# A four-layer gated cross-attention network on one core: matmuls that nobody reads in front of each norm's transposes

## The chip, the cores and the metric

The kernel is one program on one core of a Trainium2 chip. A core has TensorE (PE, its weight loads are shown as PEld), VectorE (DVE), ScalarE (ACT), GpSimd (POOL) and SyncE (SP), which here only issues DMA transfers. Each engine runs its own list of instructions and waits on semaphores. The metric is the device time of one execution in microseconds (us). Lower is better.

## The reference

Eight steps are applied to `x`, 2048 tokens of 128 features (8 sequences of 256). Each step normalises `x` over its features, does something with the normalised tokens, and adds the gated result to `x`.

```python
def _layernorm(x, axis=-1, eps=1e-05):
    m = jnp.mean(x, axis=axis, keepdims=True)
    v = jnp.var(x, axis=axis, keepdims=True)
    return (x - m) / jnp.sqrt(v + eps)

x = x + tanh(g_xattn[0]) * L0_xattn(_layernorm(x), ctx, ctx, ...)   # 8 heads of 2 features, in groups
x = x + tanh(g_ffn[0])   * L0_ffn(_layernorm(x), ...)               # 8 experts, top 2, capacity 256
x = x + tanh(g_xattn[1]) * L1_xattn(_layernorm(x), ctx, ctx, ...)   # 16 heads of 64
x = x + tanh(g_ffn[1])   * L1_ffn(_layernorm(x), ...)               # int8 product
x = x + tanh(g_xattn[2]) * L2_xattn(_layernorm(x), ctx, ctx, ...)   # 16 heads of 8, biased by position
x = x + tanh(g_ffn[2])   * L2_ffn(_layernorm(x), ...)               # 15 experts, top 3, and a shared one
x = x + tanh(g_xattn[3]) * L3_xattn(_layernorm(x), ctx, ctx, ...)   # 16 heads of 8, masked
x = x + tanh(g_ffn[3])   * L3_ffn(_layernorm(x), ...)               # ternary weights
```

## The kernel before

The tokens stay in SBUF as `res.X`, 16 tiles of 128 tokens by 128 features in float32. The eight steps run one behind the other, as a row of blocks. At the end of a block all engines meet at a barrier, and the next block begins on all of them at about the same time. Within a block each engine has its own function, and the order of its instructions is the order in which they are written.

Each step begins with a block of `norm_phase`; the eight are called n0 to n7. The statistics of the tiles (`res.mv`) have been made by the step before. In the block DVE adds epsilon (line 166), ACT takes the root (line 197), and DVE turns the root into its reciprocal with one Newton step (lines 168 to 176). Then the 16 tiles are normalised into `res.xn`: three tiles of each chunk of four by DVE (line 181), the fourth by POOL (line 190). In n0, n1, n2, n4, n5 and n6 (`transposed=True`) PE turns each chunk as soon as its four tiles are there: four transposes into one of two PSUM tiles `psT` (line 218), which ACT copies into `res.xnT` (line 201). Chunk c needs the copy of chunk c-2 to be done, as there are two PSUM tiles. Until the first chunk is there, PE has nothing to do in this block.

In n1 PE also has the router's work: behind the transposes of chunk c come the logits of chunk c-1 (`router.chunk`, line 880), float32 matmuls of the turned tokens with 8 router columns. After n1 the block `queue_up` makes the lists of tokens for the experts, mostly on DVE, and then `queued_experts` runs the 8 experts of layer 0. There POOL gathers each expert's tokens by indirect DMA (line 1163), PE turns them (`turn`, line 1183), multiplies by the first weights (line 1196) and, after ACT's activation (line 1215), by the second (line 1203). `turn(0)` waits for the first gather.

Behind the other norms come: attention of layer 0 (n0), attention of layer 1 (n2), the projections of the queries at line 1618 and their copies by ACT at line 1762 (n4 and n6, `narrow_attention`), and the experts of layer 2 with their router's matmuls at line 896 (n5, `experts`). `res.identb` and `res.onesb` are an identity matrix and a matrix of ones in bf16; they are made once by the first block.

Of the kernel before, what the change touches and what calls it, by code (L numbers as in the profile page):

```python
# [13 lines left out]
P = 128  # L14
# [59 lines left out]


CTX_LOADS = 4


def load_phase(nc, io, res):

    with Phase(nc, "load") as ph:
        loaded, gates_in, gates_done = ph.sem("loaded"), ph.sem("gates_in"), ph.sem("gates_done")
        ones_done, cast_done = ph.sem("ones_done"), ph.sem("cast_done")
        raw_gates = ph.sb("raw_gates", [P, 8])
        res.qkv_in, res.ctx_in = ph.sem("qkv_in"), [ph.sem(f"ctx_in{i}") for i in range(CTX_LOADS)]
        x_in = [ph.sem(f"x_in{c}") for c in range(NCHUNK)]
        stats_done, aggr_done = ph.sem("stats_done"), ph.sem("aggr_done")
        bias_in, bias_cut = ph.sem("bias_in"), ph.sem("bias_cut")
        with ph.block() as block:
            @block.sync  # L90
            def _(sp):
# [7 lines left out]
                sp.dma_start(res.w_qkv[:], io["L0_w_qkv"]).then_inc(res.qkv_in, 16)  # L99
                for i in range(CTX_LOADS):  # L100
                    n = NTILE // CTX_LOADS
                    sp.dma_start(res.ctxT[:, n * i:n * i + n], io["ctxT"].rearrange("d (t n c) -> d t n c", n=P, c=2)[:, n * i:n * i + n]).then_inc(res.ctx_in[i], 16)
# [34 lines left out]
                dve.wait_ge(aggr_done, NTILE)  # L137


def tile_stats(dve, res, t, n, base, stats_done, aggr_done):  # L140

    for k in range(n):
        tile = bass.ds(t + k, 1)
        dve.bn_stats(res.stats[:, tile, :].rearrange("p o s -> p (o s)"), res.X[:, tile, :].rearrange("p o d -> p (o d)")).then_inc(stats_done, 1)
    dve.wait_ge(stats_done, base + n)
    for k in range(n):
        tile = bass.ds(t + k, 1)
        dve.bn_aggr(res.mv[:, tile, :].rearrange("p o s -> p (o s)"), res.stats[:, tile, :].rearrange("p o s -> p (o s)")).then_inc(aggr_done, 1)


def norm_phase(nc, io, res, name, transposed=True, router=None):


    with Phase(nc, name) as ph:
        std = ph.sb("std", [P, NTILE])
        r0 = ph.sb("r0", [P, NTILE])
        rr = ph.sb("rr", [P, NTILE])
        rstd = ph.sb("rstd", [P, NTILE])
        var_eps = ph.sb("var_eps", [P, NTILE])
        psT = [ph.ps(f"psT{i}", [P, CHUNK]) for i in range(2)]  # L160
        var_done, std_done, newton = ph.sem("var_done"), ph.sem("std_done"), ph.sem("newton")
        xn_done, xn_pool, turned, copied = ph.sem("xn_done"), ph.sem("xn_pool"), ph.sem("turned"), ph.sem("copied")
        with ph.block() as block:
            @block.vector
            def _(dve):
                dve.tensor_scalar(var_eps[:], res.mv[:, :, 1], LN_EPS, None, ALU.add).then_inc(var_done, 1)
                dve.wait_ge(std_done, 1)
                dve.reciprocal(r0[:], std[:]).then_inc(newton, 1)
                dve.wait_ge(newton, 1)
                dve.tensor_tensor(rr[:], r0[:], r0[:], ALU.mult).then_inc(newton, 1)  # L170
                dve.wait_ge(newton, 2)
                dve.tensor_tensor(std[:], rr[:], var_eps[:], ALU.mult).then_inc(newton, 1)
                dve.wait_ge(newton, 3)
                dve.tensor_scalar(rr[:], std[:], -0.5, 1.5, ALU.mult, ALU.add).then_inc(newton, 1)
                dve.wait_ge(newton, 4)
                dve.tensor_tensor(rstd[:], r0[:], rr[:], ALU.mult).then_inc(newton, 1)  # L176
                dve.wait_ge(newton, 5)
                for c in range(NCHUNK):
                    for k in range(3):
                        t = 4 * c + k  # L180
                        dve.tensor_scalar(res.xn[:, t, :], res.X[:, t, :], res.mv[:, t, 0:1], rstd[:, t:t + 1],  # L181
                                          ALU.subtract, ALU.mult).then_inc(xn_done, 1)
                dve.wait_ge(xn_done, 3 * NCHUNK)

            @block.gpsimd
            def _(pool):
                pool.wait_ge(newton, 5)
                for c in range(NCHUNK):
                    t = 4 * c + 3
                    pool.tensor_scalar(res.xn[:, t, :], res.X[:, t, :], res.mv[:, t, 0:1], rstd[:, t:t + 1],  # L190
                                       ALU.subtract, ALU.mult).then_inc(xn_pool, 1)
                pool.wait_ge(xn_pool, NCHUNK)

            @block.scalar
            def _(act):
                act.wait_ge(var_done, 1)
                act.activation(std[:], var_eps[:], ACT.Sqrt).then_inc(std_done, 1)
                if transposed:
                    for c in range(NCHUNK):
                        act.wait_ge(turned, c + 1)  # L200
                        act.copy(res.xnT[:, c * CHUNK:(c + 1) * CHUNK], psT[c % 2][:]).then_inc(copied, 1)
                    act.wait_ge(copied, NCHUNK)

            @block.sync
            def _(sp):
                if router:
                    router.sync(sp)

            @block.tensor
            def _(pe):  # L210
                if transposed:
                    for c in range(NCHUNK):
                        if c >= 2:
                            pe.wait_ge(copied, c - 1)
                        pe.wait_ge(xn_done, 3 * c + 3)
                        pe.wait_ge(xn_pool, c + 1)
                        for k in range(4):
                            last = pe.transpose(psT[c % 2][:, k * P:(k + 1) * P], res.xn[:, 4 * c + k, :], res.ident[:])  # L218
                        last.then_inc(turned, 1)
                        if router and c >= 1:  # L220
                            pe.wait_ge(copied, c)
                            router.chunk(pe, c - 1)
                    if router:
                        pe.wait_ge(copied, NCHUNK)
                        router.chunk(pe, NCHUNK - 1)
# [32 lines left out]
def attend_layer0(nc, io, res, O, scale):  # L258
# [12 lines left out]
    with Phase(nc, "a0a") as ph:  # L271
# [59 lines left out]
        with ph.block() as block:  # L331
# [67 lines left out]
            def _(pe):  # L399
# [29 lines left out]
                def bias(out, at, n):  # L429
                    pe.matmul(out, res.onesb[0:3, :], res.b_parts[:, at:at + n], start=True, stop=False, skip_group_check=True)  # L430
# [4 lines left out]
                def project(t):  # L435

                    if t > 0:
                        pe.wait_ge(qkv_out, t)
                    if t % (NTILE // CTX_LOADS) == 0:
                        pe.wait_ge(res.ctx_in[t * CTX_LOADS // NTILE], 16)  # L440
                    bias(psF[:], 0, 6 * rows)
# [667 lines left out]
def queued_experts(nc, io, res, xn_dram, y_dram, weight, token, target):  # L1109
# [10 lines left out]
    with Phase(nc, "f0e") as ph:  # L1120
# [11 lines left out]
        psY = [ph.ps(f"psY{i}", [P, ROW_HALVES, D]) for i in range(2)]  # L1132
# [5 lines left out]
        with ph.block() as block:  # L1138
# [37 lines left out]
            @block.tensor  # L1176
            def _(pe):
                def turn(e):
                    pe.wait_ge(x_in[e], 16 * ROW_HALVES)
                    if e >= 2:  # L1180
                        pe.wait_ge(x_copied, e - 1)
                    for r in range(ROW_HALVES):
                        last = pe.transpose(psT[e % 2][:, r * P:(r + 1) * P], xg[:, e, r, :], res.ident[:])
                    last.then_inc(turned, 1)

                turn(0)
                for e in range(E):
                    b = e % 2
                    if e + 1 < E:
                        turn(e + 1)  # L1190
                    pe.wait_ge(w_in[b], 64 * (e // 2 + 1))
                    pe.wait_ge(x_copied, e + 1)
                    for k in range(HC):
                        if e > 0:
                            pe.wait_ge(acted, (e - 1) * HC + k + 1)
                        pe.matmul(psH[k][:], w1[b][:, k * P:(k + 1) * P], xgT[b][:], start=True, stop=True).then_inc(hidden, 1)
                    if e >= 2:
                        pe.wait_ge(y_copied, e - 1)
                    for r in range(ROW_HALVES):
                        pe.matmul(psY[b][:, r, :], res.ones[:], b2[b][:], start=True, stop=False)  # L1200
                        for k in range(HC):
                            pe.wait_ge(acted, e * HC + k + 1)
                            last = pe.matmul(psY[b][:, r, :], hT[b][:, k, r * P:(r + 1) * P], w2[b][:, k, :], start=False, stop=(k == HC - 1))
                    last.then_inc(made, 1)
# [1433 lines left out]
```

## Time and profile before

| what | before |
|---|---|
| median of 3 runs | 1673.1 us (1671.96 to 1673.65) |
| the profiled execution's own time | 1677.28 us |
| its span, first to last instruction | 1675.4 us |
| PE busy in the span | 1389.0 us (83%), 10166 matmuls and as many weight loads |
| DVE busy | 1072.0 us (64%) |
| ACT busy | 779.2 us (47%) |
| POOL busy | 640.2 us (38%) |
| mean granted TensorE clock | 0.89 |

The span lies inside the profiled execution; 1.9 us of that execution lie around it. The granted clock is the share of TensorE's full speed that the chip lets through: 1.00 is 2.4 GHz and 0.50 is 1.2 GHz, and there is nothing in between but means over a stretch. A matmul's shown duration contains its way through the array, so the rate of a row of matmuls is read from their starts and not from the mean duration of one.

### The profile page before, as it was taken

Reading aid. Unit: us, or ns where it says so; the run is one execution under the profiler, and the core shown is the slowest. Engines: PE = TensorE matmul, PEld = TensorE weight load, DVE = VectorE, ACT = ScalarE, POOL = GpSimd, SP = SyncE. Lnnn points to the kernel's source line nnn. Section 1 sums busy time; section 2 is a strip of 40 time slices with the busy share of each in tenths; the row PEclk is TensorE's granted clock in tenths of the full one; section 3 lists DMA queues with packets and bytes.
Section 4 is the critical chain, followed back from the end, with each engine's and each line's share of the span. In section 5 each row is a group of like instructions: output and inputs, shape, how many; then the busy total and the mean of one; then the engine's idle time right before and its main releaser. Section 6 shows DMA issues by size and latency. Waiting matters only on the chain. (4 is left out here: it accounts for less than half of the span.)

```text
span 1675.4 us, 30429 instructions
## 1 busy us (share of the span) xinstructions
PE 1389.0 (83%) x10166; PEld 743.0 (44%) x10166; DVE 1072.0 (64%) x3273; ACT 779.2 (47%) x1105; POOL 640.2 (38%) x433
## 2 busy tenths in 40 slices
PE   5999956549999999996238899996899669999982
PEld 3444345426666666664103333332666413333331
DVE  4878733266666666654957677763555687777735
ACT  3777721336666656652104455554233315555550
POOL 4666514316667666675422112201400342233000
PEclk9999967859999999997557999998799759999995
DMA  4666624435334323300063334300100133212000
GB/s 148 212 219 219 240 86 122 126 120 202 145 140 151 126 63 134 133 1 7 15 142 81 71 67 111 81 3 3 31 20 20 32 76 67 41 37 54 20 2 28
DMA packets 85514, 150.68 MB, mean 90 GB/s; under 512 B 18011, under 2 KB 57078, under 8 KB 81789
## 3 DMA queue, kind: packets, MB, share of 16 engines
q1 hardware_dynamic: 82262, 120.87, 25.3%
q10 hardware_dynamic: 1824, 25.17, 3.8%
q0 software_dynamic: 1296, 2.89, 0.6%
q8 instruction: 81, 1.33, 0.3%
q14 instruction: 51, 0.42, 0.1%
HBM read 99.95 MB, written 48.26 MB: 88 GB/s over the span
## 5 line engine op out<-in xcount | busy, mean ns | idle before, releaser
L1841 DVE CUSTOM_DVE_ANT_0 a_junk<-a_psM,a_madd 128x512 bf16<-128x512 f32 x512 | 332.1, 683 | 100.0 <-issue 97.2
L1787 ACT ACTIVATE a_probs<-a_psE 128x1024 f32<-128x1024 f32 x256 | 262.2, 1024 | 225.5 <-PE a_psE L1678 224.5
L2242 DVE TENSOR_REDUCE a_mx<-a_psM 128x1 f32<-128x512 f32 x236 | 148.2, 669 | 124.6 <-PE a_psM L2067 124.6
L1678 PE MATMUL a_psE<-a_maddT,res_identb 64*128 64x512 bf16 x1024 | 221.5, 388 | 2.1
L1655 PE MATMUL a_psM<-narrow_k_op,narrow_q_op 57*128 57x512 bf16 (+1 forms) x512 | 152.9, 415 | 58.8 <-DMA narrow_q_op<-a_qs 36.5
L190 POOL TENSOR_SCALAR res_xn<-res_X,res_mv,n_rstd 128x128 f32<-128x128 f32 x32 | 27.1, 854 | 402.3 <-DVE n_rstd L176 402.3
L2204 ACT ACTIVATE a_probs<-a_psE 128x1024 f32<-128x1024 f32 x128 | 130.9, 1025 | 85.2 <-PE a_psE L2089 81.8
L1689 PE MATMUL a_psO<-a_probs,narrow_values 128*32 128x256 f32 x2048 | 163.7, 393 | 2.7 <-ACT a_probs L1787 1.1
L2037 POOL TENSOR_TENSOR a_half_sum<-a_probs 128x1024 f32<-128x1024 f32 x64 | 150.9, 2357 | 33.1 <-ACT a_probs L2204 32.8
L2085 PE MATMUL a_psE<-a_qT,a_kT 64*128 64x256 f32 x1024 | 133.4, 380 | 0.0
L2101 PE MATMUL a_psO<-a_probs,a_values 128*64 128x256 f32 x1024 | 124.6, 385 | 0.8 <-ACT a_o_raw L2188 0.8
L2224 DVE RECIPROCAL a_o_raw<-a_o_raw 128x256 f32<-128x256 f32 x64 | 111.4, 1740 | 14.8 <-ACT a_o_raw L2188 14.8
L1672 PE MATMUL a_psE<-narrow_q_op,narrow_k_op 60*128 60x256 bf16 (+1 forms) x1024 | 103.0, 278 | 12.4 <-DMA narrow_q_op<-a_max_parts 12.4
L812 DVE SCALAR_TENSOR_TENSOR res_X<-f2e_psY,f_combine,res_X 128x128 f32<-128x128 f32 x256 | 70.9, 344 | 59.0 <-PE f2e_psY L752 58.6
L2085 PEld LDWEIGHTS a_psE<-a_qT,a_kT 64*128 64x128 f32 x1024 | 98.5, 189 | 19.6 <-issue 2.4
L1655 PEld LDWEIGHTS a_psM<-narrow_k_op,narrow_q_op 57*128 57x128 bf16 (+1 forms) x512 | 41.7, 96 | 139.7 <-DVE a_mx L1841 92.6
L1593 POOL TENSOR_SCALAR a_madd<-a_mask 128x1024 bf16<-128x1024 int32 x8 | 29.3, 3668 | 189.4 <-DMA a_maskT<-in_maskT 189.4
L2101 PEld LDWEIGHTS a_psO<-a_probs,a_values 128*64 128x64 f32 x1024 | 68.0, 136 | 51.1 <-issue 20.5
L2024 POOL TENSOR_TENSOR a_OT<-a_o_raw 128x256 f32<-128x256 f32 x64 | 46.7, 730 | 103.9 <-DVE a_o_raw L2224 103.8
L793 ACT ACTIVATE f2e_hT<-f2e_psH,f2e_b 128x512 f32<-128x512 f32 x64 | 43.9, 687 | 89.6 <-PE f2e_psH L743 89.6
L2041 POOL TENSOR_TENSOR a_key_sum<-a_half_sum 128x512 f32<-128x512 f32 x64 | 81.2, 1269 | 9.1
L218 PE MATMUL n_psT<-res_ident,res_xn 128*128 128x128 f32 x96 | 23.1, 427 | 72.8 <-DVE res_xn L181 72.8
(333 smaller groups left out, 2541.3 us busy)
## 6 DMA issues: line engine op xcount, KB each, us to landing
wide_k<-a0a_k_stage SPq DMA_DIRECT2D x32, 512.0 KB, 3.1
wide_v<-a0a_v_stage SPq DMA_DIRECT2D x32, 512.0 KB, 4.3
a_k_part<-wide_k SPq DMA_DIRECT2D x64, 256.0 KB, 3.5
a_kT<-wide_k ACTq DMA_DIRECT2D x6, 2048.0 KB, 8.5
a_values<-wide_v ACTq DMA_DIRECT2D x6, 2048.0 KB, 8.8
keys<-a0a_parts SPq DMA_DIRECT2D x96, 64.0 KB, 2.0
narrow_k_op<-keys SPq DMA_DIRECT2D x32, 192.0 KB
f0e_w<-in_L_W SPq DMA_DIRECT2D x16, 256.0 KB
```

The lines of the kernel that those rows point to most:

```text
L1655: pe.matmul(psM[j][:], q_op[r][group, s // 2, s % 2 * P:(s % 2 + 1) * P], k_op[r][group, s // 2, :], start=True, stop=True).then_inc(max_s ...
L1672: pe.matmul(psE[s % 2][:, j, k, :], k_op[r][group, s // 2, at:at + P], q_op[r][group, s // 2, :], start=(k == 0), stop=False, skip_group_c ...
L1678: return pe.matmul(psE[s % 2][:, j, :, :], res.identb[group, :], maddT[r][group, s % 2 * 2:s % 2 * 2 + 2, :], start=False, stop=last, skip ...
L1689: last = pe.matmul(psO[32 * j:32 * j + 32, g, :], values[r][:, t, h, :], probs[:, h % (2 * QUAD), t, :], start=(s == 0 and t == 0), stop=( ...
L1787: act.activation(probs[:, head:head + 2, k:k + 2, :], psE[s % 2][:], ACT.Exp).then_inc(exped, 1)
L1841: dve.tensor_tensor_reduce(junk[j][:], psM[j][:], madd[r][:, t, :], 1.0, -3.0e38, ALU.add, ALU.max, mx[r][:, max_place(h, t):max_place(h, ...
L2037: pool.tensor_tensor(half_sum[:], probs[p % 2][:, :, 0:2, :], probs[p % 2][:, :, 2:4, :], ALU.add).then_inc(halved, 1)
L2085: pe.matmul(psE[half][:, j, k, :], kT[r][group, p, at:at + P], qT[r][group, p, :], start=(k == 0), stop=False, skip_group_check=True)
L2101: pe.matmul(psO[j * WIDE_E:(j + 1) * WIDE_E, 0, :], values[r][:, k, at:at + WIDE_E], probs[p % 2][:, j, k, :], start=(k == 0), stop=False, ...
L2204: act.activation(probs[p % 2][:, :, 2 * half:2 * half + 2, :], psE[half][:], ACT.Exp).then_inc(exped, 1)
L2224: dve.reciprocal(o_raw[p % 2][:, 1, :], o_raw[p % 2][:, 1, :]).then_inc(inverted, 1)
L2242: dve.tensor_reduce(mx[r][:, at:at + 1], max_bank(2 * p + t, j, first), AX.X, ALU.max).then_inc(max_read, 1)
```

## The change

In front of the transposes of each of the six transposed norms, and in front of the first expert's `turn(0)`, PE is given 36 matmuls of the bf16 identity with the bf16 matrix of ones, each 128 rows, 128 weight columns and 128 moving columns. They wait for nothing. Their result goes to a new PSUM tile `psI` (in the norms) or to a part of `psY[1]` that is written again before it is read (in the experts), and nobody reads it.

```diff
+IDLE_MATMULS = 36
...
+def keep_busy(pe, res, bank, n):
+    for _ in range(n):
+        pe.matmul(bank, res.identb[:], res.onesb[:], start=True, stop=True)
...
         psT = [ph.ps(f"psT{i}", [P, CHUNK]) for i in range(2)]
+        psI = ph.ps("psI", [P, P])
...
             def _(pe):
                 if transposed:
+                    keep_busy(pe, res, psI[:], IDLE_MATMULS)
                     for c in range(NCHUNK):
...
                     last.then_inc(turned, 1)
 
+                keep_busy(pe, res, psY[1][:, 0, :], IDLE_MATMULS)
                 turn(0)
                 for e in range(E):
```

## Rows read from the trace of the kernel before

**Rows 1.** The page: granted TensorE clock in 40 slices of 41.9 us, in tenths.
```profile
PEclk9999967859999999997557999998799759999995
```

**Rows 2.** Windows: stretch, length, busy us by engine, PEclk, DMA share, GB/s.
```profile
217.70:221.20 3.50, 3.47 (x17) 3.47 (x18) 0.00 (x0) 0.59 (x1) 0.00 (x0) 0.51 0.28 58
221.20:227.60 6.40, 6.40 (x59) 6.40 (x59) 5.29 (x22) 1.17 (x2) 0.00 (x0) 1.00 0.01 2
228.00:231.40 3.40, 0.03 (x1) 0.00 (x0) 2.24 (x13) 0.00 (x0) 0.00 (x0) 1.00 0.00 0
...
235.50:245.80 10.30, 10.25 (x48) 9.82 (x48) 2.38 (x9) 2.35 (x4) 2.30 (x3) 0.50 0.01 2
...
265.40:268.90 3.50, 0.00 (x0) 0.00 (x0) 1.58 (x12) 0.00 (x0) 0.74 (x1) 1.00 0.06 6
...
273.40:279.20 5.80, 5.00 (x15) 3.88 (x16) 0.85 (x2) 2.68 (x5) 3.79 (x4) 0.50 0.25 68
```

**Rows 3.** Windows, same columns: transposes of n2, then stretches behind n4 and n6.
```profile
343.90:347.40 3.50, 3.50 (x16) 2.83 (x16) 2.22 (x9) 1.73 (x3) 2.50 (x3) 0.50 0.00 0
347.50:350.80 3.30, 0.84 (x4) 0.30 (x2) 0.00 (x0) 1.43 (x3) 2.03 (x2) 1.00 0.28 58
...
839.10:845.80 6.70, 3.77 (x8) 1.27 (x8) 4.08 (x8) 1.93 (x4) 0.13 (x1) 1.00 0.81 204
...
1330.40:1333.80 3.40, 3.40 (x4) 1.43 (x5) 0.69 (x2) 0.69 (x1) 3.31 (x3) 0.50 0.78 128
```

**Rows 4.** Timeline of n0: start us, us, engine, line, operation, tiles, count, idle before.
```profile
11.29 0.17 DVE L166 TENSOR_SCALAR n_var_eps<-res_mv 128x16 f32<-128x16 f32 x1 [0.60 <-PEq L89]
...
13.90 3.49 DVE L181 TENSOR_SCALAR res_xn<-res_X,res_mv,n_rstd 128x128 f32<-128x128 f32 x12
...
14.99 3.75 PE L218 MATMUL n_psT<-res_ident,res_xn 128*128 128x128 f32 x16 [14.99 <-DVE res_xn L181]
...
18.78 0.59 ACT L201 COPY res_xnT<-n_psT 128x512 f32<-128x512 f32 x1 [0.27 <-PE n_psT L218]
```

**Rows 5.** Timeline of n1.
```profile
234.40 3.48 DVE L181 TENSOR_SCALAR res_xn<-res_X,res_mv,n_rstd 128x128 f32<-128x128 f32 x12
...
235.48 1.96 PE L218 MATMUL n_psT<-res_ident,res_xn 128*128 128x128 f32 x8 [7.45 <-DVE res_xn L181]
...
242.33 3.42 PE L880 MATMUL f0r_psL<-ahead_wg,res_xnT 128*128 128x8 f32 x16
```

**Rows 6.** Timeline of PE in layer 0's output projection, transposes at either clock.
```profile
217.73 1.12 PE L648 MATMUL a0o_psT<-res_ident,a_O 128*128 128x128 f32 x4 [0.92 <-DMA a0o_bo<-in_L_bo]
...
221.63 0.60 PE L648 MATMUL a0o_psT<-res_ident,a_O 128*128 128x128 f32 x4
222.07 0.39 PE L661 MATMUL a0o_psY<-a0o_bo,res_ones 128*128 128x128 f32 x2
```

**Rows 7.** Timeline of PE in layer 1's int8 step; then these matmuls' durations.
```profile
814.01 0.63 PE L2388 MATMUL q_psY<-q_wq,q_xq 128*128 128x128 bf16 x4
...
L2388 PE MATMUL q_psY<-q_wq,q_xq x16: 266/314/314, 814.0 to 823.6; 128*128 128x128 bf16 x16
```

**Rows 8.** Timeline of n4 and behind it, then of the same work behind n6.
```profile
832.20 0.17 DVE L166 TENSOR_SCALAR n_var_eps<-res_mv 128x16 f32<-128x16 f32 x1 [0.58 <-PEq L2305]
...
834.86 3.75 PE L218 MATMUL n_psT<-res_ident,res_xn 128*128 128x128 f32 x16 [10.91 <-DVE res_xn L181]
...
840.88 0.60 ACT L1762 ACTIVATE a_y<-a_psM 128x512 f32<-128x512 f32 x1 [1.65 <-PE a_psM L1618]
...
1332.55 0.69 ACT L1762 ACTIVATE a_y<-a_psM,a_bqs 128x512 f32<-128x512 f32 x1 [2.67 <-PE a_psM L1618]
```

**Rows 9.** Timeline of the first expert of layer 0.
```profile
267.50 0.30 DVE L1231 MEMSET f0e_b<- 128x128 f32 x2 [0.65 <-PEq L990]
...
273.38 0.69 PE L1183 MATMUL f0e_psT<-res_ident,f0e_xg 128*128 128x128 f32 x2 [8.04 <-DMA f0e_xg<-f_xn,f_token]
...
275.35 3.62 PE L1196 MATMUL f0e_psH<-f0e_xgT,f0e_w 128*128 128x256 f32 x8
```

## The prediction

> **What bounds the kernel now.** I read the page first: PE is busy for 83% of the span (the table above), and the digits of the granted clock show where it works at half speed [rows 1]. (The 9 of the first slice is not borne out: the 16 transposes of n0 take 3.75 us [rows 4], as long as those of n2 at 0.50 [rows 3].) The slow slices are few, so the second view was the windows, laid over the stretches where the clock is down, to see what PE did before the clock rose or fell; the reader is to look at the PE column and at PEclk. The third was the timeline of each norm, to see who waits for whom. The kernel is a row of blocks with barriers, so no one engine bounds it: each block has its own bound, and what a block loses at its end the whole kernel loses.
>
> In a transposed norm, ACT's root, the Newton step on DVE and then the normalising set the pace. In n0, DVE begins at 11.29, normalises from 13.90 for 3.49 us, and PE's first transpose starts at 14.99; PE has stood idle until then. The last copy starts at 18.78 and ends 0.59 later, at 19.37, which is 2.0 us behind the last normalised tile [rows 4]. Those 2.0 us are the share of PE and ACT. In n1, PE's router work ends at 242.33 + 3.42 = 245.75, though DVE has normalised everything at 234.40 + 3.48 = 237.88 [rows 5]: here PE is the bound for nearly 8 us, busy for 10.25 of 10.30 us at a clock of 0.50 [rows 2].
>
> What the clock followed: in the output projection PE worked without a gap from 217.7, and the clock was 0.51 up to 221.2 and 1.00 behind it. PE's matmuls ended near 228, and the clock stayed at 1.00 until 231.4. In queue_up, PE was idle from 265.4, and the clock was 1.00 until 268.9; then it was 0.50 in the first expert until 279.2, with PE at dense work from 275.35 [rows 2, 9]. In n2 the transposes alone, 3.50 us without a gap, had 1.00 behind them [rows 3]. So the three rises had 3.5 to 3.9 us of dense work ahead of them, and the two falls about 3.4 us of idling.
>
> **The change, part by part.** *The 36 matmuls.* Nearest row: bf16, 128 rows, 128 weight columns, 128 moving columns, at the low clock in the int8 step. Four take 0.63 us and the last alone 0.31, so they follow each other at (0.63 - 0.31) / 3 = 0.107 us, weight loads included [rows 7]. So 36 take 3.85 us at 0.50 and, at half the time each, 1.9 at 1.00. PE's count rises by 7 x 36 = 252, to 10418. They issue no DMA, wait for nothing and are on no other queue, so SP, POOL, ACT and DVE see nothing of them. What hides them is PE's idle start of each block: 14.99 - 11.29 = 3.70 us in n0 [rows 4], the same form in n1, n2, n5 and n6, but 834.86 - 832.20 = 2.66 us in n4, where no table is loaded ahead of the root [rows 8]. If all 36 ran at the low clock, the transposes would start 3.85 - 3.70 = 0.15 us late in five norms and 3.85 - 2.66 = 1.2 us late in n4. Without any cover each place would cost 3.85 us.
>
> *The transposes of n0, n2, n5, n6.* At the low clock four transposes take 1.12 us, at the high one 0.60, and PE is free for the next work after 222.07 - 221.63 = 0.44 us [rows 6]. In n0 the last four tiles are normalised at 13.90 + 3.49 = 17.39; PE starts 0.2 us later (as with the first chunk), needs 0.60, then ACT 0.59 and some 0.1 between: 18.9, against 19.37. That is 0.5 us for each of the four norms, 2.0 together. Bounds: 0.15 us lost each (clock not up), 0.5 gained each.
>
> *n1.* By halves, a turn takes PE 0.44 us and a router chunk 0.86 (before 3.42 / 2 = 1.71). If the clock stays up throughout: turn 0 from 235.5; turn 1 to 236.8; router 0 to 237.7; turn 2 to 238.1; router 1 to 239.0; turn 3 to 239.4; routers 2 and 3, with ACT's copy between, to 241.1. That is 4.65 us before 245.75. But this stretch did not raise the clock while PE was in it for 10.25 us [rows 2], so I don't count on it to hold the clock. If the clock falls 3.4 us after the last extra matmul, as in the rows, near 238.9, then turn 3 (0.9) and routers 2 and 3 (1.71 each) are left at the low rate and end near 243.3: 2.45 us gained. I take the middle, 3.5; bounds 0.15 lost (clock not up) and 4.65 gained.
>
> *n4 and n6, the work behind.* In n4 the clock had come up by itself, and ACT waited 1.65 us for the first projection; in n6 at 0.50 it waited 2.67 [rows 3, 8]. So n6 can gain 1.0 more if the clock lasts over the barrier; I take 0.6, since the idle gap there is short. n4 has the 1.2 us of delay against 0.5 us of faster transposes, and its projection is fast already: I take 0, bounds 2.2 lost (1.2, and 1.0 if the clock isn't up for the projection) and 0.5 gained.
>
> *The first expert.* The block starts near 267.5, and the matmuls end between 269.4 and 271.4, but the dense work, which needs both gathers, starts at 275.35 [rows 9]. That is 4 us or more of near idling, in which the rows let the clock fall. I take 0.2; bounds 0, and 1.7 for matmuls of 3.6 us run at twice the speed.
>
> *What takes up the gains.* The transfers behind the norms (gathers of layer 1's keys, router weights, masks) are issued in the next block, behind the barrier, so they start earlier too; I cost them at nothing.
>
> *Sum.* 2.0 + 3.5 + 0.6 + 0 + 0.2 = 6.3 us. The profiled execution took 1677.28 us, 1.9 of it around the span, and becomes 1671.0. It was 4.2 us above the median of the runs; against 1673.1 the forecast is 1666.8.
>
> **A rule against it.** In n2, PE did nothing but transposes while the clock was 0.50, and it was 1.00 behind them [rows 3]. The Trainium skill, "TensorE: Matmul & The Clock Gate", Part 4, says that a transpose doesn't count as PE work for the clock gate and doesn't get the full clock; by that rule the transposes would gain nothing at any norm. Without the 2.0 us of four norms and the 4 x 0.46 of n1's turns the sum would be 2.5 and the time 1670.6, against 6.3 and 1666.8 by the rows. The rows disagree with the rule, and the transposes at 0.60 us in place of 1.12 [rows 6] do too.
>
> **The rivals.**
> 1. *The clock comes up too late, or not for this kind of work.* For it: 3.85 us is only as long as the runs ahead of the three rises, so the rise can fall behind the first transposes. Against it: PE goes on with transposes, and those of n2 had 1.00 behind them. Price: with no rise in front of any transposes, 5 x 0.15 + 1.2 = 1.95 us lost: 1675.0. With the rise only part way, 1670.5 to 1674. The Trainium skill's rule on transposes, above, would land here.
> 2. *n1 gives nothing, the others do*: the clock falls before the router's matmuls. For it: 10.25 us of this work at 0.50. Against it: the fall came some 3.4 us after dense work. 2.0 + 0.6 + 0.2 = 2.8 gained: 1670.3.
> 3. *Slower: the matmuls outlast their cover.* If a load and its matmul didn't overlap, one would cost some 0.10 more, say 0.21 us, 36 of them 7.6: late by 3.9 in five norms, 4.9 in n4 and, as 267.5 + 7.6 = 275.1 is 1.7 us past the first expert's transposes at 273.38 [rows 9], 1.7 in the experts: 26 us lost, less the 6.3 gained: 1693. It decides where six norms' lateness eats 6.3 us: 216 x pace - 21.2 = 6.3, a pace of 0.127 us; for 0.2% slower, 0.143. The row has 0.107, at the low clock, with different weights each time, so little speaks for it.
>
> **How the numbers follow.** A measurement of this kernel can tell about 0.2%, 3.3 us, from no change. The forecast (n1 gaining 1.5 or more, most norms 0.5) has a chance of 0.68; rival 1 has 0.17; rival 2 has 0.08; rival 3, whole or in part, 0.07. The upper terms give 2.0 + 4.65 + 1.0 + 0.5 + 1.7 = 9.9 gained, 1663.2; that all meet is unlikely, but the work behind n0 may also catch a raised clock, so I go to 1663. At the other end rival 1's partial cases reach 1674. The range 1663 to 1674 leaves out the worst of rival 1 and all of rival 3. Faster needs more than 3.3 us: the forecast's case less a small part, 0.66. Within 0.2%: 0.27, from rivals 1 and 2 and that part. Slower: 0.07.
>
> **What would show it.** In the profile after: a group of 252 matmuls from the new line, some of them at half the spacing; PEclk at 1.00 in most windows over the transposes of n0, n1, n2, n5, n6; from DVE's first instruction to ACT's last copy 7.6 us in n0 in place of 8.1; from there to the end of the router's matmuls in n1 about 10.5 us in place of 14.0 (231.8 to 245.75); the first transpose of n4 up to 1.2 us later against DVE's start; the first expert unchanged. Wrong would be: extra matmuls spaced over 0.127 us; PEclk at 0.50 over the transposes with the extra matmuls ended; the router at 1.71 us a chunk all through; or a later wait, on a DMA behind a norm, that grows by what the norm gave.

## The result, and the profile after

The changed kernel took 1663.2 us (median of 15 runs, 1657.35 to 1667.17); the kernel before, run beside it, took 1670.4 us (15 runs, 1666.67 to 1675.17). The ratio is 0.9957, 95% interval 0.9946 to 0.9969: 7.2 us less (5.2 to 9.0), where 6.3 had been forecast. So it became faster, and the time lies inside the range, but only 0.2 us above its lower end of 1663. The kernel before came out 2.7 us below the median from which the forecast started, and that is most of the 3.6 us between the forecast time and the measured one; that this drift did not carry the time out of the range was luck.

The profiled execution after took 1660.93 us, with a span of 1659.1. Against the 1675.4 of before that is 16.3 us, more than twice what the medians say: one execution is no measure of a kernel whose runs spread over 10 us, so I compare stages, and only those which repeat.

First the page of the changed kernel, with the digits of the granted clock that answer to [rows 1], in slices of 41.5 us.

```profile
PEclk8999978769999999996558999998899859999995
```

The sixth to ninth slices, where n1, layer 0's experts and n2 lie, read 7876 in place of 6785; most others are as they were. A slice is too wide to show a norm. Next the windows of the changed kernel, with the columns of [rows 2]: the extra matmuls of n1, then n1's transposes and router; the extra matmuls of n6 and its transposes; the three parts of the start of the first expert.

```profile
229.90:233.30 3.40, 3.30 (x32) 3.33 (x33) 1.80 (x9) 1.50 (x2) 0.60 (x1) 0.50 0.00 0
233.30:240.10 6.80, 6.11 (x55) 5.58 (x53) 2.80 (x10) 2.45 (x5) 2.83 (x5) 1.00 0.00 0
...
1308.50:1311.20 2.70, 2.70 (x28) 2.70 (x27) 2.04 (x9) 0.45 (x2) 1.01 (x2) 0.50 0.03 6
1311.20:1315.00 3.80, 2.88 (x19) 1.99 (x17) 2.25 (x9) 2.23 (x4) 2.52 (x3) 0.90 0.00 0
261.20:264.60 3.40, 3.35 (x36) 3.34 (x36) 0.30 (x2) 0.00 (x0) 2.23 (x2) 0.58 0.59 157
264.60:267.40 2.80, 0.14 (x3) 0.00 (x0) 0.00 (x0) 0.00 (x0) 1.98 (x3) 1.00 0.86 230
267.60:274.20 6.60, 5.74 (x18) 4.63 (x19) 0.85 (x2) 2.96 (x5) 3.50 (x4) 0.50 0.23 61
```

In n1 the matmuls that nobody reads run at 0.50 up to 233.3, and all that follows, the transposes and the router's 8-column matmuls, runs at 1.00 where [rows 2] had 0.50. In the first expert the clock also comes up over the 36 in this profile, but it is 1.00 while PE idles and 0.50 again for the dense work.

Now the timeline of the changed kernel, in order of time, with the columns of [rows 4]: n0, n1, the first expert, n4 and the work behind it, and the first projections behind n6.

```profile
11.22 3.89 PE L143 MATMUL n_psI<-res_onesb,res_identb 128*128 128x128 bf16 x36 [11.22 <-PEq L90]
11.23 0.17 DVE L173 TENSOR_SCALAR n_var_eps<-res_mv 128x16 f32<-128x16 f32 x1 [0.60 <-PEq L90]
...
14.95 0.64 PE L226 MATMUL n_psT<-res_ident,res_xn 128*128 128x128 f32 x4
...
18.11 0.59 ACT L208 COPY res_xnT<-n_psT 128x512 f32<-128x512 f32 x1 [0.23 <-PE n_psT L226]
...
230.00 0.17 DVE L173 TENSOR_SCALAR n_var_eps<-res_mv 128x16 f32<-128x16 f32 x1 [1.47 <-PEq L65]
...
236.40 0.96 PE L888 MATMUL f0r_psL<-ahead_wg,res_xnT 128*128 128x8 f32 x8
...
237.69 1.90 PE L888 MATMUL f0r_psL<-ahead_wg,res_xnT 128*128 128x8 f32 x16
...
269.63 3.62 PE L1205 MATMUL f0e_psH<-f0e_xgT,f0e_w 128*128 128x256 f32 x8
...
820.42 3.78 PE L143 MATMUL n_psI<-res_onesb,res_identb 128*128 128x128 bf16 x36 [8.23 <-PEq L2314]
...
824.03 1.05 PE L226 MATMUL n_psT<-res_ident,res_xn 128*128 128x128 f32 x8
...
828.74 0.60 ACT L1771 ACTIVATE a_y<-a_psM 128x512 f32<-128x512 f32 x1 [1.65 <-PE a_psM L1627]
...
1316.85 1.48 ACT L1771 ACTIVATE a_y<-a_psM,a_bqs 128x512 f32<-128x512 f32 x2 [1.73 <-PE a_psM L1627]
```

n0: four transposes take 0.64 us in place of a quarter of 3.75 [rows 4], and the last copy ends at 18.70, 7.5 behind DVE's first instruction. n1: the router ends at 237.69 + 1.90 = 239.59, 9.6 behind DVE's first instruction; from the end in [rows 5] it was 14.0. Its last sixteen matmuls took 1.90 us in place of 3.42. n4: the transposes start 3.61 behind the block's start in place of 2.66 [rows 8], and eight of them take 1.05. Behind n6, ACT waits 1.73 in place of 2.67 [rows 8]. The first expert's products take 3.62 us, as before [rows 9].

Stages in us, each read from its timeline as above; a norm is from DVE's first instruction to ACT's last copy, n1 to the end of its router.

| stage | before | after | forecast gain | gain |
|---|---|---|---|---|
| n0, n2, n5, n6 | 8.07, 8.12, 8.07, 8.19 | 7.46, 7.62, 7.62, 7.62 | 2.0 | 2.1 |
| n1 to the router's end | 13.97 | 9.58 | 3.5 | 4.4 |
| n4 | 7.03 | 6.66 | 0 | 0.4 |
| first projections behind n6 | 2.67 | 1.73 | 0.6 | 0.9 |
| block of the first expert to its first output copied | 14.33 | 15.18 | 0.2 | -0.85 |
| sum | | | 6.3 | 7.0 |

The 7.0 agrees with the 7.2 of the runs (5.2 to 9.0), but so would 6.1 without the 0.9 behind n6, which was not seen to reach the end of the attention behind it (below). That the sum comes so near the forecast's 6.3 is in part luck: n1 gained 0.9 more than forecast, and the first expert came out 1.05 worse. What the two spans differ by beyond that lies mostly in layer 0's experts, which, from the start of the first expert's block to n2, took 72.7 us in the profile of before and 66.6 to 69.4 in that of after and the twelve below, with the extra matmuls and without: a chance of that one execution.

### The profile page after: what moved, and what is told of

It is laid out like the page before. It is cut to its first block and busy times, and to the rows that moved or that the text cites. A ratio compares the mean times of both kernels' runs of the same rounds, so it can differ in the third digit from the quotient of the medians.

```text
span 1659.1 us, 30925 instructions
## 1 busy us (share of the span) xinstructions
PE 1394.5 (84%) x10410; PEld 753.1 (45%) x10418; DVE 1068.8 (64%) x3273; ACT 779.0 (47%) x1105; POOL 640.2 (39%) x433
## 5 line engine op out<-in xcount | busy, mean ns | idle before, releaser
L760 PEld LDWEIGHTS f2e_psY<-f2e_w,f2e_hT 128*128 128x128 f32 x512 | 65.8, 194 | 36.1 <-issue 19.8
```

## Experiments

All were timed over five rounds beside the kernel before, each with one profile.

**The norms without the expert, the expert without the norms, n1 alone.** Three kernels with the extra matmuls at some of the seven places only.

```diff
# e1: norms only
-                keep_busy(pe, res, psY[1][:, 0, :], IDLE_MATMULS)
# e2: the first expert only
-                    keep_busy(pe, res, psI[:], IDLE_MATMULS)
# e3: n1 only (the first expert's taken out as in e1)
-                    keep_busy(pe, res, psI[:], IDLE_MATMULS)
+                    if router:
+                        keep_busy(pe, res, psI[:], IDLE_MATMULS)
```

> The 36 matmuls stay in front of the six norms' transposes and go from the first expert. Theory A (the clock is up over the transposes, n1's router and the work just behind n0 and n6, and the expert's 36 do nothing): the same as the whole change, a ratio to the kernel before near 0.9957 (7 us less); from DVE's first instruction in n1 to the end of its router's matmuls 9.6 to 11.5 us in place of 14.0. Theory B (the 4.8 us by which the eight experts of layer 0 were shorter in the changed kernel's profile come from the expert's 36 matmuls): 4.8 us less gain, a ratio near 0.9985, and the experts' block back at 72.7 us from its first DVE instruction to the next norm's.

> The 36 matmuls stay in front of the first expert alone. Theory A: no difference, ratio 1.000 within 0.002; the clock over the expert's first weights' product is 0.5 as before, since the gathers land 3 us and more behind the last of the 36. Theory B: 4.8 us less, ratio 0.997, and 67.9 us in place of 72.7 from the experts' first DVE instruction to the next norm's.

> The 36 matmuls stay in n1 alone. Theory A: n1 gives most of what the whole change gives: its router's matmuls end 9.6 to 11.5 us behind DVE's first instruction in place of 14.0, the other norms are as before (8.0 to 8.2 us to the last copy, 7.0 in n4), and the ratio is near 0.9975 (2.5 to 4.4 us less). A rival, that the gain is spread over all places and n1 is an accident of one profile: ratio 0.999 to 1.000 and 13 us or more in n1.

Measured: e1 1660.7 us, ratio 0.9948 (0.9929 to 0.9966); e2 1670.2 us, 0.9994 (0.9978 to 1.0011); e3 1665.4 us, 0.9975 (0.9960 to 0.9991). The norms carry the gain, and none of it is seen to come from the first expert's 36. n1 alone is worth 4.2 us by the ratio (1.5 to 6.7), and its router ended 9.59 us behind DVE's first instruction in that profile, so 4.4 by the timeline; the other norms kept their times of before within 0.15 us. In e2, where the first expert's 36 stand alone, its first output came at 14.48 us in place of 14.33: nothing gained. The windows of e2 over the 36 and behind them, with the columns of [rows 2]:

```profile
267.60:271.60 4.00, 3.94 (x36) 3.76 (x36) 0.31 (x2) 0.00 (x0) 2.60 (x3) 0.50 0.56 153
271.60:275.70 4.10, 1.17 (x5) 0.72 (x5) 0.42 (x1) 0.00 (x0) 3.19 (x4) 0.50 0.70 193
```

Here the clock did not come up at all: it was 0.50 over the 36 and in the wait behind them. Of the six profiles with 36 in front of the first expert it came up in three (the changed kernel, e8, e9) and stayed at 0.50 in three (e2, e6, e11). In the norms transposes follow the 36 at once, and it came up in every profile.

**What in the 36 does it: eight columns in place of 128, and 16 in place of 36.**

```diff
# e4: the same number of instructions, little work in each
-        pe.matmul(bank, res.identb[:], res.onesb[:], start=True, stop=True)
+        pe.matmul(bank[:, 0:8], res.identb[:], res.onesb[:, 0:8], start=True, stop=True)
# e10
-IDLE_MATMULS = 36
+IDLE_MATMULS = 16
```

> At all seven places there are 36 matmuls, but with 8 moving columns in place of 128: as many instructions, weight loads and waits, and a sixteenth of the columns. Theory A: the clock doesn't come up ahead of the transposes, all norms stay as before (8.0 to 8.2 us to the last copy in n0, n2, n5 and n6, 14.0 to the router's end in n1), ratio 1.000 within 0.002. Theory C (it is enough that PE and its instruction stream have been busy ahead of the transposes, whatever the clock): the same gain as the change, ratio 0.996, 9.6 to 11 us in n1.

> 16 extra matmuls in place of 36 at all seven places; they take 16 x 0.107 = 1.7 us and end about 2 us before the first transpose. Theory A (the extra matmuls count because the clock is up when the transposes begin, and 3.5 to 3.9 us of work went ahead of each rise seen so far): the clock is not up for the first transposes; n0 stays at 7.9 to 8.1 us from DVE's first instruction to ACT's last copy (8.07 before, 7.46 with 36), n1's router ends 11.5 to 14.0 us after DVE's first instruction (13.97 before, 9.58 with 36), and the ratio to the kernel before lies between 0.998 and 1.001. Rival (any dense work in the idle start will do, and 36 were more than needed): n0 7.5, n1 9.6, ratio 0.995, and n4's first transpose at 2.7 in place of 3.6, which would make it a little faster than the changed kernel.

Measured: e4 1670.6 us, ratio 1.0006 (0.9994 to 1.0019); e10 1666.8 us against 1668.5 beside it, 0.9994 (0.9978 to 1.0010). In both n0 took 8.07 or 8.08 us and n1's router ended at 13.96 or 13.97, as before. The timeline of PE in n1 of the narrow kernel (e4), then the windows of n1 of the kernel with 16 (e10), over the matmuls and over the transposes and the router:

```profile
232.61 1.10 PE L143 MATMUL n_psI<-res_onesb,res_identb 128*128 128x8 bf16 x36 [3.75 <-PEq L65]
236.30 1.96 PE L226 MATMUL n_psT<-res_ident,res_xn 128*128 128x128 f32 x8 [2.60 <-DVE res_xn L188]
...
243.15 3.42 PE L888 MATMUL f0r_psL<-ahead_wg,res_xnT 128*128 128x8 f32 x16
```

```profile
231.00:234.80 3.80, 1.87 (x16) 1.63 (x17) 2.19 (x10) 1.50 (x2) 1.00 (x2) 0.50 0.00 0
234.80:245.10 10.30, 10.27 (x48) 9.86 (x48) 2.42 (x9) 2.35 (x4) 2.33 (x3) 0.50 0.01 2
```

36 matmuls that keep PE busy for 1.10 us, or 16 for 1.87, leave n1 as it was, the router's sixteen at 3.42 us and the clock at 0.50. It is not the presence of instructions on PE that speeds the norms up but the clock. In the six norms of the changed kernel it came up 3.1 to 5.5 us behind the first of the 36: while they ran or, in n5 and n6, over the transposes behind them. With 16, which were done after 1.87 us, it did not come up in n1. Nor did n1's own 10.27 us of transposes and 8-column matmuls raise it, although they held it at 1.00 once it was up (windows above).

**The cover taken away: 108 in front of each norm.**

```diff
-                    keep_busy(pe, res, psI[:], IDLE_MATMULS)
+                    keep_busy(pe, res, psI[:], 3 * IDLE_MATMULS)
```

> 108 extra matmuls in front of each norm's transposes, 36 in front of the first expert. By the paces seen (0.107 us at the low clock, half at the high one; 72 took 5.45 us) 108 take about 7.5 us, 3.8 more than the idle start of 3.7 hides. Theory A (the 36 cost nothing only because the idle start of a norm hides them): each norm ends about 3.2 us later than with 36, n0 about 10.7 in place of 7.46, n4 about 10.7 in place of 6.66, n1's router at 12.7 in place of 9.58; six times 3.2 to 4.0 is 20 us, 1682 us, ratio 1.007 to the kernel before. Rival (what PE does in a norm is off the path that sets the end): norms and time as with 36, ratio 0.995.

Measured: 1686.3 us, ratio 1.0115 (1.0090 to 1.0141). The timeline of PE in n0:

```profile
12.07 7.91 PE L143 MATMUL n_psI<-res_onesb,res_identb 128*128 128x128 bf16 x108 [12.07 <-PEq L90]
19.81 1.04 PE L226 MATMUL n_psT<-res_ident,res_xn 128*128 128x128 f32 x8
```

The 108 took 7.91 us, the transposes started 4.0 us later than with 36, and n0, n1, n2, n4, n5 and n6 ended 3.3, 3.9, 2.9, 4.1, 3.5 and 3.7 us later: 21.4 together, near the 20 expected. The span grew by 25.9; the other 4.5 lie in stretches that scatter as much between other profiles. So the 36 are free only while the root and the normalising keep PE waiting, and a norm's PE is on the path.

**The first expert again: 72, then 110.**

```diff
# e7
-                keep_busy(pe, res, psY[1][:, 0, :], IDLE_MATMULS)
+                keep_busy(pe, res, psY[1][:, 0, :], 2 * IDLE_MATMULS)
# e12
-                keep_busy(pe, res, psY[1][:, 0, :], IDLE_MATMULS)
+                keep_busy(pe, res, psY[1][:, 0, :], 110)
```

> The whole change, with 72 in place of 36 matmuls in front of the first expert, so that they last until about the time when its tokens land. Theory A: the clock is 1.00 over the first expert's products, and from the block's first DVE instruction to the first expert's output it takes 13.2 to 14.4 us in place of 15.2; ratio 0.0005 below the change's own, too little to be told in the time alone. Rival (the first expert is bound by its transfers, or 72 are late for the tokens): 15 us or more.

> The changed kernel with 110 extra matmuls in front of the first expert in place of 36. With 72 they ended at about 5.5 us in the block, the clock was 1.00 up to the first dense products and 0.50 for them. 110 end at about 7.5 us, near the arrival of the gathers. Theory A (the first expert gains nothing only because its dense work waits for gathers and the clock falls in that wait): the clock is 1.00 for the first expert's first products, 8 products of 256 columns take about 1.9 us in place of 3.6, and the first output is copied 1.5 us earlier, near 13.6 us against 15.2. Of the whole that is 0.1%, 1661 to 1662 us, at the limit of what a measurement tells. Rival (the clock does not follow what PE did before, or the gathers come later for the matmuls): products at 3.6 us, first output at 15 us or later.

Measured: e7 1661.2 us, ratio 0.9949 (0.9932 to 0.9966); e12 1662.4 us, 0.9962 (0.9946 to 0.9978): neither can be told from the changed kernel. With 72 the clock fell at 271.2 and the products began at 271.27, at 3.57 us for eight. With 110, the timeline of PE, and the windows before the rise, behind it and over the first products:

```profile
260.79 9.14 PE L143 MATMUL f0e_psY<-res_onesb,res_identb 128*128 128x128 bf16 x110 [2.10 <-PEq L998]
269.77 0.60 PE L1191 MATMUL f0e_psT<-res_ident,f0e_xg 128*128 128x128 f32 x4
270.77 1.97 PE L1205 MATMUL f0e_psH<-f0e_xgT,f0e_w 128*128 128x256 f32 x8 [0.39 <-DVE f0e_xgT L1237]
```

```profile
260.80:266.80 6.00, 6.00 (x57) 6.00 (x58) 0.31 (x2) 0.00 (x0) 4.12 (x4) 0.50 0.71 187
266.80:269.70 2.90, 2.90 (x55) 2.90 (x53) 0.00 (x0) 0.00 (x0) 2.22 (x3) 1.00 0.38 98
```

The products now take 1.97 us in place of 3.62, as the clock theory has it. But the clock rose 6.0 us behind the first of the 110 (2.8 in the changed kernel, 261.2 to 264.0), so that they took 9.14 us and not 7.5, PE came free for the transposes at 269.8, and the products began 1.6 us later in the block. The first output was copied at 15.65 us against 15.18: the gain was there and was paid out again in front of it.

**Other low stretches: layer 2's router, layer 1's attention, layer 0's output projection.** The clock is low in more places with PE waiting ahead of them. e6 adds 36 ahead of layer 2's router; e8 adds 36, and 8 at each pair of heads, in the first step of layer 1's attention; e13 is e8 without the first expert's 36 and with 130 in front of layer 0's output projection.

```diff
# e6, experts()
+                keep_busy(pe, res, psY[1][:, 0, :], 36)
                 router.tensor(pe)
# e8, layer 1's attention, behind the first query; then before each further pair
+                    if first and v == 0:
+                        keep_busy(pe, res, psO[:, 0, 0:P], IDLE_MATMULS)
...
+                            if first and v == 0 and p > 0:
+                                keep_busy(pe, res, psO[:, 0, 0:P], 8)
# e13, end of layer 0's attention
+                pe.wait_ge(k_cut[1], 3 * n_chunks)
+                keep_busy(pe, res, psK[:, 0:P], 130)
```

> The whole change, and 36 more such matmuls in front of the router's matmuls of layer 2's experts, behind n5, where PE waits for the router's weights. Theory A (the clock is what counts, and it holds through a router's narrow matmuls as it did in n1): these 32 matmuls take 3.5 to 5 us in place of 7.0, the block is 2 to 3.4 us shorter, and the ratio to the kernel before is some 0.0015 to 0.002 below the change's own. Rival (the forecast's middle way: such matmuls can't hold the clock, n1 was helped by the transposes in between): the clock is at 0.5 again before they are half done, 6 us or more, no difference beyond 1 us.

> The whole change, and, in the first step of layer 1's attention, where no output is made yet, 36 more such matmuls while PE waits for the first keys and 8 ahead of each further pair's maximum, where PE waits for ScalarE. Theory A: the loop of query, ScalarE's casts and maximum, 3.24 us a pair at clock 0.50, becomes some 2.5 us at 1.00, and from n2's last copy to the next norm it is 4 to 6 us shorter (438.0 before and after); ratio 0.003 below the change's own. Rival (the loop waits for the keys' transfers, or the attention makes up the lead later, since ScalarE bounds it): shorter by 1 us or nothing.

> The changed kernel without the 36 in front of the first expert, with the extra matmuls of the earlier run in the first step of layer 1's attention, and with 130 in PE's 8.2 us of idling ahead of layer 0's output projection (they wait until that tile has been read). Theory A (whatever dense work PE does at the low clock on the path gains from extra matmuls in an idle stretch in front of it, and the gains add up): the output projection's first seven microseconds run at 1.00, n1 begins about 2 us earlier against the end of that attention, layer 1's attention is 6 us shorter as in the earlier run, the norms as in the changed kernel; about 1655 us, ratio 0.991. Rival (the output projection waits for its bias's transfer and is held by it): the projection's gain is under 0.5 us, 1657 us, ratio 0.9925 as in the earlier run.

e6: 1659.4 us, ratio 0.9934 (0.9910 to 0.9958), which overlaps the changed kernel's interval. Two timelines of layer 2's router, of the changed kernel and then of e6:

```profile
1161.16 7.00 PE L904 MATMUL f2e_psL<-f2e_wg,res_xnT 128*128 128x15 f32 x32 [4.74 <-DMA f2e_bg<-in_L_router_b]
...
1177.21 3.59 POOL L1437 CAST masks_pad<-f2e_pad_i 128x4096 bf16<-128x4096 uint8 x1
...
1179.38 1.68 DVE L923 TENSOR_TENSOR f2e_prob<-f2e_prob,f2e_top 128x240 f32<-128x240 f32 x1
...
1181.10 0.40 ACT L909 ACTIVATE f2e_prob<-f2e_prob 128x240 f32<-128x240 f32 x1 [3.57 <-DVE f2e_prob L923]
```

```profile
1161.89 4.64 PE L905 MATMUL f2e_psL<-f2e_wg,res_xnT 128*128 128x15 f32 x32 [1.48 <-DMA f2e_bg<-in_L_router_b]
...
1177.89 3.59 POOL L1438 CAST masks_pad<-f2e_pad_i 128x4096 bf16<-128x4096 uint8 x1
...
1178.26 3.48 DVE L924 TENSOR_TENSOR f2e_prob<-f2e_prob,f2e_top 128x240 f32<-128x240 f32 x1
...
1181.78 0.40 ACT L910 ACTIVATE f2e_prob<-f2e_prob 128x240 f32<-128x240 f32 x1 [5.37 <-DVE f2e_prob L924]
```

The router's matmuls did take 4.64 us in place of 7.00. But DVE's subtraction, now started earlier against POOL's cast, took 3.48 us in place of 1.68, and in both it ended 0.26 us behind that cast (1181.06 behind 1180.80, 1181.74 behind 1181.48). From the end of n5's copies to n6 the stretch took 151.96 us, 151.95 to 151.99 in seven of the other profiles, that of before among them, and never less than 150.46: nothing came through. Whether the ratio of e6 has anything real in it beyond the norms stays open.

e8: 1657.4 us (1655.89 to 1659.63), ratio 0.9925 (0.9905 to 0.9946), the lowest median of the study, though the interval touches the changed kernel's. Layer 1's attention, from the end of n2's copies to n3, took 431.8 us; it took 436.9 to 438.3 in all twelve profiles without that edit. PE in its first pairs of heads, in the changed kernel and then in e8:

```profile
341.06 0.61 PE L2076 MATMUL a_psM<-a_kb,a_qb 64*128 64x512 bf16 x2 [3.07 <-ACT a_kb L2189]
341.60 1.22 PE L2063 MATMUL a_psX<-res_xnT,ahead_wq 128*128 128x256 f32 x2
...
344.35 0.61 PE L2076 MATMUL a_psE<-a_kb,a_qb 64*128 64x512 bf16 x2 [0.98 <-ACT a_kb L2189]
```

```profile
342.31 0.39 PE L2076 MATMUL a_psM<-a_kb,a_qb 64*128 64x512 bf16 x2 [1.10 <-ACT a_kb L2193]
342.64 0.70 PE L2063 MATMUL a_psX<-res_xnT,ahead_wq 128*128 128x256 f32 x2
...
344.86 0.39 PE L2076 MATMUL a_psE<-a_kb,a_qb 64*128 64x512 bf16 x2 [0.65 <-ACT a_kb L2193]
```

One pair follows the other after 2.55 us in place of 3.29, because each wait of PE for ACT's copy used to be followed by work at half the rate: the clock was 0.50 from 339.1 to 369.9 in the changed kernel, and 1.00 from 333.6 to 357.5 in e8. From the first pair to the eighth it took 19.42 us (342.31 to 361.73) in place of 24.16 (341.06 to 365.22), which is 4.7 of the 6.15 us.

e13: 1659.2 us (1654.33 to 1669.53), ratio 0.9954 (0.9937 to 0.9971), so the gains didn't add up. Layer 1's attention was short again (430.5 us). The windows of PE ahead of the output projection, in its gap, over its first transposes and behind them:

```profile
207.30:214.80 7.50, 7.47 (x131) 7.25 (x129) 0.00 (x0) 0.62 (x2) 0.00 (x0) 1.00 0.83 303
214.80:217.40 2.60, 0.00 (x0) 0.00 (x0) 0.00 (x0) 0.00 (x0) 0.00 (x0) 1.00 0.04 16
217.40:218.00 0.60, 0.53 (x4) 0.42 (x4) 0.17 (x1) 0.00 (x0) 0.00 (x0) 1.00 0.00 0
218.00:224.90 6.90, 5.73 (x28) 5.64 (x28) 1.03 (x3) 1.39 (x3) 0.00 (x0) 0.51 0.19 41
```

The matmuls ended at 214.8, the block began at 217.4, and the clock fell at 218.0, before the products: both theories missed, since neither had the gap. Layer 0's attention was 215.2 us long in that profile (210.9 to 214.1 in the others); PE had been idle for 2.6 us at its end, so the extra matmuls didn't hold it up directly, and what did is open.

**The changed kernel again.**

> The changed kernel itself once more, beside the three above on the same chip. Ratio 0.9957 within 0.002; the norms as in its first profile (7.5 us to the last copy in n0, 7.6 in n2, n5 and n6, 9.6 to the router's end in n1), if the clock meets these places alike in every execution; n1 anywhere from 9.6 to 14 if it doesn't.

Measured: 1661.8 us, ratio 0.9946 (0.9924 to 0.9967), beside 0.9957 for the first time. n1 took 9.58 us again and n0 7.53.

## Why the prediction held, and where its terms were off

*The 36 cost nothing.* Right. They take 3.89 us in n0 and 3.78 in n4, where the clock rose over the last of them, and 4.00 in n5, where all ran at 0.50, so they follow each other at (4.00 - 0.31) / 35 = 0.105 us where 0.107 was worked out; the first transposes start at 3.72 in n0 against 3.70, and 0.95 us later in n4 against up to 1.2. The 108 show the cover: without it a norm ends 2.9 to 4.1 us later. Rival 3 had this price, but needed a pace above 0.127, which did not come.

*Four norms, 2.0 us.* Right: 2.1. Rival 1 (the clock too late for the transposes) came true in part in n5 and cost little: the clock came up at 1154.9, 1.7 us behind the first transpose, and 0.45 us was gained all the same, as the norm's end hangs on the turn of the last chunk, which began at 1155.8. Four transposes took 0.63 to 0.65 us in n0, where four at 0.50 take 1.12 [rows 6]. The Trainium skill, "TensorE: Matmul & The Clock Gate", Part 4, says that a transpose doesn't get the full clock; the trace disagrees again. That transposes alone bring the clock up is shown less firmly than the prediction has it: in the kernel before, the same sixteen had 1.00 behind them in n2 and n4 [rows 3], but 0.50 until 1183.7 in n5 (they ended at 1169.1) and until 1333.9 in n6 (1329.3).

*n1, 3.5 us.* The mechanism was right and the term too small: 4.4. The step that missed is "I don't count on it to hold the clock". The clock stayed at 1.00 from 233.3 to 240.1, over every turn and router chunk, and fell 0.6 us behind PE's last matmul (239.6), not 3.4 as in the two falls that the prediction read. The forecast inferred from a stretch that did not raise the clock that it would not hold it either. The all-high case, 4.65, was nearly met, and rival 2 fell: e3 gave 4.2 us from n1 alone.

*n4, nothing.* 0.4 in the profile of after: the delay came, but the transposes, at 0.52 us for four where 16 took 3.75, made up more than that. The clock had been coming up by itself only behind them [rows 3, 8].

*n6's projections, 0.6.* 0.94 came, nearly the bound of 1.0, and ACT's wait was 1.72 or 1.73 in all profiles with n6's 36 or more but one, where the clock had fallen again and it was 2.52 (e12). It can't be seen at the end of layer 3's attention, which took 307.0 to 309.0 us in the nine profiles with n6's matmuls and 307.8 to 308.9 in the other five (before, e2, e3, e4 and e10). That this term reaches the kernel's time is not shown.

*Not in the sum: the work behind n0.* ACT's first copy there came 1.90 us behind the norm in place of 2.74. It did not show at the end of layer 0's attention (212.4 us before, 211.3 after, and 211.3 to 213.2 in the four profiles in which n0 was not faster), so this 0.8 is not counted.

*The first expert, 0.2.* This missed in sign, and lies outside its bounds of 0 and 1.7. By itself the edit gave nothing: in the changed kernel for the reason given, as the clock was down again before the dense work, but in e2 because it had not come up, a case that the prediction didn't have. And in all nine profiles in which n1 was faster by 4 us, the first output came later in its block, 15.0 to 15.8 us in place of 14.3 to 14.6; with n1 sped up alone (e3) it was 15.26. So 0.4 to 1.4 us of n1's gain is given back there, and by the few profiles there are it isn't made up later: all eight experts took 67.4 to 69.4 us in the nine and 66.6 to 67.3 in e2, e4 and e10 (the 72.7 of before stands alone). The transposes, which wait for the gathers, started at 6.4 to 7.4 us in seven of the nine in place of 5.6 to 6.3, which is some of it. The clock is likely to be another part: it came up over the dense work 12.8 to 13.6 us into the block in eight of the nine (in e12 it was up already), and 11.7 to 12.0 us into it in the kernel before, e2, e4 and e10. How the two share the loss stays open.

*What takes up the gains, nothing.* True of the norms' own ends, but not of the first expert, whose gathers came later as just told: the step that costed the transfers behind the norms at nothing missed there.

## What to carry to other kernels

Look for stretches with PE at half clock on the path and an idle stretch of PE just ahead of them, and fill that idle time with matmuls that are as dense as real ones and end just before the real work; too few gave nothing here, and too many cost 3 to 4 us each time. Look in the profile whether the clock did come up: with the transposes right behind the 36 it came up every time, with a wait behind them in three profiles of six. Count such a gain only where PE's rate decides what ends last: layer 2's router ran 2.4 us faster and lost it to DVE's wait beside POOL. Where the real work waits for a transfer at an uncertain time, as in the first expert and the output projection, the clock is easily gone again.

## What the runs showed that was not expected

- Matmuls of 8 columns with transposes between them left the clock at 0.50 for 10.3 us (before, e4 and e10), and ran at 1.00 to their end when it was already there.
- The rise came at different distances from the first dense matmul: 2.8 us (261.2 to 264.0) in the first expert of the changed kernel, 3.3 in its n1 (230.0 to 233.3), 6.0 with 110 (260.8 to 266.8), and none behind 4.0 us of matmuls in the first expert of e2. The time to the rise can't be planned to a microsecond.
- DVE's subtraction in layer 2's router took 0.6 to 3.5 us in the thirteen profiles in which it started while POOL's cast ran, and in each it ended 0.26 us behind that cast; in e11 it started behind the cast's end and took 0.41. The Trainium skill, "SBUF — State Buffer", section "SBUF: two separate sides", says that DVE and POOL share a pair of ports as an exclusive lock, held for the whole instruction, when a DVE instruction has two inputs in SBUF and POOL reads SBUF; the trace agrees, 1181.06 behind 1180.80 and 1181.74 behind 1181.48.
